# The last step's second LayerNorm, its sum with x and its stores, done by pairs of graphs on two store queues

### What is the reference?

```python
def layernorm(x, gamma, beta): ...   # over the features, with gamma and beta
x0 = x
x = relu(layernorm_without_gamma_beta(x))
for l in range(3):
    scores = leaky(x @ wi[l] + (x @ wj[l]).T + attn_b[l]), masked by adj
    h  = layernorm(x + softmax(scores) @ x, g1[l], beta1[l])
    ff = gelu(h @ W1[l] + b1[l]) @ W2[l] + b2[l]
    x  = layernorm(h + ff, g2[l], beta2[l])        # "LN2"
return x0 + x
```

### What was edited?

In the last step alone, the transposes back go by halves of the features (k outside, graphs inside), and statistics, reciprocal root, centring and scaling go by pairs of graphs. x plus beta2 is formed in `xin` ahead of the residual, and the scaling adds that, so the sum with x has no operation of its own behind it. The stores of graphs 0 and 2 are issued by SyncE, those of 1 and 3 by ScalarE. In every step GpSimd's sum with x for the step before now stands ahead of its last split of G, not behind it.

```diff
@@ -168,6 +168,7 @@
         glo_ready = sem("glo_ready")
         glo_pool = sem("glo_pool")
         w2_done = sem("w2_done")
+        xb_ready = sem("xb_ready")
         ft0_ready = sem("ft0_ready")
         ft_read = sem("ft_read")
         back_ready = sem("back_ready")
@@ -177,7 +178,6 @@
         rs2_steps = sem("rs2_steps")
         x_done = sem("x_done")
         o_ready = sem("o_ready")
-        o_last = sem("o_last")
 
         x_g = x.rearrange("(i q) n d -> i n q d", q=GPI)
         out_g = out.rearrange("(i q) n d -> i n q d", q=GPI)
@@ -281,8 +281,8 @@
                 sp.wait_ge(o_ready, g + 1)
                 sp.dma_start(xin[:, :, :], x_g[g + 1, :, :, :]).then_inc(s_xin, 16)
                 sp.dma_start(out_g[g, :, :, :], xs[:, g, :, :]).then_inc(s_out, 16)
-            for q in range(GPI):
-                sp.wait_ge(o_last, q + 1)
+            for q in range(0, GPI, 2):
+                sp.wait_ge(x_done, GPI * (STEPS - 1) + q + 1)
                 sp.dma_start(out_g[ITEMS - 1, :, q, :], xs[:, ITEMS - 1, q, :]).then_inc(s_out, 16)
             sp.wait_ge(s_out, 16 * (ITEMS - 1 + GPI))
 
@@ -368,12 +368,17 @@
                     split_h(nxt, 1 - p)
                 if input_group(l, i, 4) is not None:
                     rstd(input_group(l, i, 4), mv0, in_mv, ve0, rs0, in_rs)
-                split_g(at(l, i, 0), KH - 1)
                 if prev is not None and layer(l, i, -1) == L - 1:
                     output(prev, group(l, i, -1))
+                split_g(at(l, i, 0), KH - 1)
 
             steps(pool, body)
-            rstd(STEPS - 1, mv2, mv2_done, ve2, rs2, rs2_steps)
+            for b in range(BANKS):
+                two = slice(b * PER, (b + 1) * PER)
+                pool.wait_ge(mv2_done, GPI * (STEPS - 1) + (b + 1) * PER)
+                nc.gpsimd.tensor_tensor(ve2[:, two], mv2[:, two, 1], epsc[:, two], ALU.add).then_inc(rs2_steps, 1)
+                pool.wait_ge(rs2_steps, 2 * (STEPS - 1) + 2 * b + 1)
+                nc.gpsimd.tensor_tensor(rs2[:, two], ve2[:, two], mhalf[:, two], ALU.pow).then_inc(rs2_steps, 1)
 
 
         @block.scalar
@@ -506,6 +511,9 @@
                         w2_hi_part(l + 1, 0, 4)
 
             steps(act, body)
+            for q in range(1, GPI, 2):
+                act.wait_ge(x_done, GPI * (STEPS - 1) + q + 1)
+                nc.scalar.dma_start(out_g[ITEMS - 1, :, q, :], xs[:, ITEMS - 1, q, :]).then_inc(s_out, 16)
 
 
         @block.vector
@@ -773,18 +781,29 @@
 
             steps(dve, body)
             last = STEPS - 1
+            dve.wait_ge(s_xin, 16 * 2 * ITEMS)
+            nc.vector.tensor_tensor(xin[:, :, :], xin[:, :, :],
+                                    be2r[:, L - 1, :].unsqueeze(1).broadcast_to([P, GPI, D]), ALU.add).then_inc(xb_ready, 1)
             residual2(last, last % 2, L - 1)
-            statistics2(last)
-            dve.wait_ge(bn2, GPI * STEPS)
-            aggregate2(last)
-            centre2(last, ITEMS - 1, L - 1)
-            finish2(last, ITEMS - 1, L - 1)
-            dve.wait_ge(s_xin, 16 * 2 * ITEMS)
-
-            for q in range(GPI):
-                dve.wait_ge(x_done, GPI * last + q + 1)
-                nc.vector.tensor_tensor(xs[:, ITEMS - 1, q, :], xs[:, ITEMS - 1, q, :], xin[:, q, :],
-                                        ALU.add).then_inc(o_last, 1)
+            for b in range(BANKS):
+                dve.wait_ge(back_ready, BANKS * last + b + 1)
+                for q in range(b * PER, (b + 1) * PER):
+                    nc.vector.bn_stats(st2[:, q, :], f_of(q)).then_inc(bn2, 1)
+                dve.wait_ge(bn2, GPI * last + (b + 1) * PER)
+                for q in range(b * PER, (b + 1) * PER):
+                    nc.vector.bn_aggr(mv2[:, q, :], st2[:, q, :]).then_inc(mv2_done, 1)
+            dve.wait_ge(xb_ready, 1)
+            for b in range(BANKS):
+                for q in range(b * PER, (b + 1) * PER):
+                    dve.wait_ge(mv2_done, GPI * last + q + 1)
+                    nc.vector.scalar_tensor_tensor(out=xs[:, ITEMS - 1, q, :], in0=f_of(q), scalar=mv2[:, q, 0:1],
+                                                   in1=g2r[:, L - 1, :], op0=ALU.subtract, op1=ALU.mult).then_inc(f_free, 1)
+                dve.wait_ge(rs2_steps, 2 * last + 2 * b + 2)
+                for q in range(b * PER, (b + 1) * PER):
+                    dve.wait_ge(f_free, GPI * last + q + 1)
+                    nc.vector.scalar_tensor_tensor(out=xs[:, ITEMS - 1, q, :], in0=xs[:, ITEMS - 1, q, :],
+                                                   scalar=rs2[:, q:q + 1], in1=xin[:, q, :], op0=ALU.mult,
+                                                   op1=ALU.add).then_inc(x_done, 1)
 
 
         @block.tensor
@@ -898,7 +917,15 @@
             steps(pe, body)
             for c in range(KH - LAG, KH):
                 w2(STEPS - 1, L - 1, c, False)
-            transpose_back(STEPS - 1)
+            for k in range(KD):
+                pe.wait_ge(ft_read, KD * (STEPS - 1) + k + 1)
+                if k == 0:
+                    pe.wait_ge(f_free, GPI * (STEPS - 1))
+                for q in range(GPI):
+                    c0 = (q % PER) * D + k * P
+                    last = nc.tensor.transpose(F[:, q // PER, c0:c0 + P], rT[:, k, q * P:(q + 1) * P], ident[:, :])
+                    if k == KD - 1 and q % PER == PER - 1:
+                        last.then_inc(back_ready, 1)
 
 
 # ---- launch: one core; inputs and outputs as the reference has them ----
```

### Where does the old version spend its time?

The page is one execution under the profiler, slowest core; times in us unless marked ns, Lnnn a source line. Parts: engine busy times, 40 slices in busy tenths (PEclk is TensorE's granted clock), DMA queues, the critical chain, the costliest instruction groups (busy, mean ns, idle before and its releaser), DMA issues.

```text
span 1324.8 us, 22767 instructions
## 1 busy us (share of the span) xinstructions
PE 1276.0 (96%) x5960; PEld 1042.0 (79%) x5960; DVE 1109.8 (84%) x3074; ACT 982.4 (74%) x1758; POOL 491.2 (37%) x539
## 2 busy tenths in 40 slices
PE   1699999999999999999999999999999999999997
PEld 1488888888888878888888888887888888888885
DVE  5789999999988897877787778779898999899845
ACT  3687888788877886777677767787777677767752
POOL 3334334434432333233332333233334433543342
PEclk9699999999999999999999999999999999999999
DMA  6211111011300002000000000000111211121112
GB/s 183 56 41 33 54 35 40 32 55 32 104 9 9 9 22 83 8 8 16 8 8 8 16 8 9 9 17 9 41 40 48 71 40 41 46 71 40 41 32 80
DMA packets 57091, 50.02 MB, mean 38 GB/s; under 512 B 14160, under 2 KB 50000, under 8 KB 57040
## 3 DMA queue, kind: packets, MB, share of 16 engines
q1 hardware_dynamic: 43792, 37.25, 9.1%
q10 hardware_dynamic: 13248, 12.16, 3.1%
HBM read 40.92 MB, written 8.48 MB: 37 GB/s over the span
## 4 chain that ended last, share of the span: by engine, by line
PE 94%; ACT 2%; DVE 2%; issue 1%; DMA 1%; POOL 0%; SPq 0%; ACTq 0%; DVEq 0%
PE FT L855 40%; PE U L837 40%; PE T L812 7%; PE T L821 3%; PE F L868 3%; PE T L805 2%; DMA ab<-in_L_gnn_attn_b_dram 1%; ACT e L394 1%; ACT r L419 0%; DVE junk L526 0%; DVE t L581 0%; ACT L454 0%; ACT L394 0%; ACT Ghi L456 0%; ACT G L454 0%
## 5 line engine op out<-in xcount | busy, mean ns | idle before, releaser
L454 ACT ACTIVATE G<-U,b1c 128x512 f32<-128x512 f32 x384 | 265.7, 692 | 297.0 <-PE U L837 296.4
L618 DVE TENSOR_TENSOR Glo<-G,Ghi 128x512 fp32r<-128x512 f32 x288 | 206.2, 716 | 127.1 <-ACT Ghi L456 119.6
L855 PE MATMUL FT<-Ghi,W2hi 128*128 128x512 f32 x768 | 307.0, 400 | 1.0 <-issue 0.6
L855 PE MATMUL FT<-Glo,W2hi 128*128 128x512 f32 x768 | 304.5, 396 | 0.0
L855 PE MATMUL FT<-Ghi,W2lo 128*128 128x512 f32 x768 | 303.1, 395 | 0.0
L456 ACT ACTIVATE Ghi<-U,b1c 128x512 fp32r<-128x512 f32 x384 | 264.6, 689 | 0.0
L837 PE MATMUL U<-Hhi,W1hi 128*128 128x512 f32 x768 | 259.0, 418 | 0.8 <-ACT Ghi L456 0.5
L837 PE MATMUL U<-Hlo,W1hi 128*128 128x512 f32 x768 | 242.8, 397 | 0.0
L837 PE MATMUL U<-Hhi,W1lo 128*128 128x512 f32 x768 | 242.3, 396 | 0.0
L336 POOL TENSOR_TENSOR Hlo<-hT,Hhi 128x512 fp32r<-128x512 f32 x96 | 139.0, 1462 | 149.9 <-ACT Hhi L429 120.9
L855 PEld LDWEIGHTS FT<-Ghi,W2hi 128*128 128x128 f32 x768 | 144.5, 188 | 35.8 <-issue 3.0
(11 more groups left out here) (59 smaller groups left out, 1756.7 us busy)
## 6 DMA issues: line engine op xcount, KB each, us to landing
xin<-in_x_dram SPq DMA_DIRECT2D x32, 512.0 KB, 3.8
t<-sj_dram ACTq DMA_DIRECT2D x46, 256.0 KB, 3.1
out_dram<-xs SPq DMA_DIRECT2D x15, 512.0 KB, 4.6
adjin<-in_adj_dram SPq DMA_DIRECT2D x16, 256.0 KB, 3.9
W1raw<-in_L_gnn_W_dram SPq DMA_DIRECT2D x3, 1024.0 KB, 7.3
W2raw<-in_L_gnn_W_dram SPq DMA_DIRECT2D x3, 1024.0 KB, 9.7
aw<-in_L_gnn_attn_w_dram SPq DMA_DIRECT2D x1, 768.0 KB, 6.8
sj_dram<-sij ACTq DMA_DIRECT2D x46, 2.0 KB, 1.4
```

The source lines that it names most:

```text
L454: nc.scalar.activation(G[:, c % 2, :], U[:, c % 2, :], ACT.Gelu, bias=b1c[:, l, c:c + 1]).then_inc(gelu_done, 1)
L618: nc.vector.tensor_tensor(Glo[c % 4][:, :], G[:, c % 2, :], Ghi[c % 4][:, :].bitcast(F32), ALU.subtract).then_inc(glo_ready, 1)
L855: last = nc.tensor.matmul(FT[:, k, :], w[:, c, cols], g[:, :], start=(c == 0 and at_ == 0), stop=(c == KH - 1 and at_ == len(pairs) - 1))
```

### How fast was the old version?

| | |
|---|---|
| time, median of 3 | 1326.61 us |
| the profiled execution's own time | 1326.62 us |
| span of its profile | 1324.8 us |
| TensorE matmul busy | 1276.0 us (96%) |
| VectorE busy | 1109.8 us (84%) |
| ScalarE busy | 982.4 us (74%) |
| GpSimd busy | 491.2 us (37%) |
| TensorE's share of the chain that ended last | 94% |

### What did the forecast say?

The prediction took TensorE to bound the kernel up to its last W2 block, with the change acting in the tail behind it. Its terms, 1.43 + 0.25 + 0.4 - 0.2, about 1.9 us, gave 1324.7 us, range 1323.6 to 1325.8.

### Did it help?

Change in run time: -0.15%.

The changed kernel takes 1324.68 us (median of 22 runs, 1322.85 to 1325.34) against 1326.61 us (median of 22 runs, 1324.48 to 1327.53): a ratio of 0.9985 with a 95% interval of 0.9979 to 0.9992, 1.9 us less by the medians. The profiled execution took 1323.73 us, its span is 1321.8 us.

What follows compares the result with a forecast made beforehand.

Steps and rivals of the forecast that it cites:

- TensorE's part doesn't change, only the tail counts: Up to TensorE's last W2 block: nothing in the change shortens it; the change acts in the tail behind it.
- The separate sum, 1.43 us less: VectorE in the tail: the change takes out the separate sum with x, 1.43 us.
- Transposes by halves of the features, about 0.25 us less: Tail: two transposes instead of four stand ahead of the first statistics, about 0.25 of the eight's 1.09 us.
- Work by pairs of graphs costs VectorE 0.2 us: VectorE in the tail: pairs bring more waits inside VectorE, a guessed loss of 0.2 us.
- The reciprocal root was hidden: GpSimd in the tail: its 1.02 us power for the first pair fits under second-pair statistics and first centring.
- The second queue, 0.4 us less: End of the tail: the last store starts at once instead of behind three others, worth 0.4 us.
- x is on chip well before it is needed: Before the tail: GpSimd's sum ends near 1307.5, so x's last load is there well before 1313.7.
- In the other steps of the last layer GpSimd's split is later, within its slack: Last layer's other steps: GpSimd's split comes a microsecond later, within its slack.
- The other side: VectorE's beta2 sum slows GpSimd's last split, delaying TensorE, and the second queue starts late: together 1329.5 us; slower 0.03.
- the main term: VectorE in the tail: taking out the separate sum with x, 1.43 us.

### Why was the prediction right?

The kernel became 1.9 us faster (1326.61 to 1324.68 us), as forecast. The main cause is that the sum with x left VectorE's path behind the last matmul: with the four sums put back alone, the tail, from the start of TensorE's last W2 block to the end of the span, grew by 1.45 us, from 10.21 to 11.66. (Tails are good to 0.05 us; "unrounded" means by the trace's spans in nanoseconds.)

- **TensorE's part doesn't change, only the tail counts.** Right. From the first W1 matmul to the last W2 block TensorE took 1272.18 us before and 1272.64 after, within the spread of all fourteen profiles (1271.67 to 1272.79); the tail went from 12.12 to 10.21 us.
- **The separate sum, 1.43 us less.** Right to 0.1 us: 1.45 us when it was put back (1.38 unrounded), 1.35 of it on VectorE's path.
- **Transposes by halves of the features, about 0.25 us less.** Right: the statistics came 1.94 us behind the residual's start instead of 2.16, and with the transposes graph by graph again the tail was 0.26 us longer (0.21 unrounded).
- **Work by pairs of graphs costs VectorE 0.2 us.** Too high: with all four graphs at once VectorE took 4.98 us from the first statistics to its last result, in pairs 5.09. The tail with four at once was 10.18 us, and unrounded 0.10 us shorter than in pairs, so beside two store queues pairs cost 0.1 us. The reciprocal root was hidden, as said: by pairs it took 0.71 us and ended at 1316.68, ahead of the first scaling at 1317.23; but with four at once it didn't hold up the scaling either.
- **The second queue, 0.4 us less.** The time from VectorE's last result to the end did fall by 0.47 us (2.60 to 2.13), but the queue is only one of the causes. Alone in the kernel before it brought 0.32 us; taken out of the changed kernel it cost 0.12 (0.06 unrounded). The one queue was behind because the separate sums came every 0.34 us and an issue takes about 0.46; without them, and in pairs, the graphs come further apart. With four graphs at once and one queue the tail was 0.27 us longer than with four and two queues.
- **x is on chip well before it is needed.** The load was, at 1310.50 us, but the sum of x and beta2 ended only 0.11 us ahead of the residual, because it took 2.03 us and not 1.22: it waited for GpSimd's split. The step was right with hardly any margin. With GpSimd's old order the residual had to wait for the load, and the kernel took 1331.62 us, slower than before (ratio 1.0044).
- **In the other steps of the last layer GpSimd's split is later, within its slack.** Right, since TensorE didn't move. What the step leaves out is that VectorE waits there too: an operation of 128x4 elements on the attention scores took 2.28 us at 1233.41, under GpSimd's sum, against a median of 0.2. TensorE's stretch, as above, shows no loss from it.
- **The other side: VectorE's sum slows GpSimd's last split.** It went the other way round: the split started first, took 1.29 us as in the kernel before, and VectorE waited.

The parts add up in the profiles: 0.22 us for the halves, 1.33 for the sum (from the first statistics to its last result VectorE took 6.31 us before and 4.98 with four graphs at once and no separate sum), less 0.11 for the pairs, and 0.47 behind VectorE's last result make 1.91 us. The prediction had 0.25, 1.43, less 0.2, and 0.4. The mechanism of the main term was right. That the total came out to the tenth is partly luck: the sum and the pairs were each taken 0.1 us too large and cancel, and the 0.4 us came about although the second queue alone is not its cause.

The profiles differ by 3.0 us, more than the medians. The 1.09 us ahead of the last W2 block came from the head: the first dot products waited until 10.72 us for a small load (attn_b, 1.5 KB) in the profile before and began at 9.25 us in the one after, and the first W1 matmul came 1.55 us earlier; the stretch behind it was 0.46 us longer. With that load taken out of the wait, the kernel before ran in 1323.24 us with its tail unchanged at 12.14 us. In its profile 1.5 us of this is the load; the rest of what the head gained comes from VectorE being ahead of GpSimd in a race for which the kernel sets no order (0.69 us for the first leaky operation instead of 4.34).

### What carries over to other kernels?

Behind the last matmul every operation on the one engine that finishes the result counted here: fold a late addition into an operand that is ready early, and check when that operand's load can start, for a load that comes late cost more (6.8 us of tail here) than the fold brought (about 1.4 us). Gains that shorten the same wait don't add: a second store queue was worth 0.32 us alone and about 0.1 us beside the others. When two profiles differ, cut them at a common instruction first; a third of the difference here was made 1300 us earlier by a load that has nothing to do with the change.

### What did the runs show of the hardware?

- A VectorE operation with two inputs in SBUF waited for a whole GpSimd operation that had started ahead of it: 4.34 us against 0.69 us for the leaky operation on the first scores, under 4.50 us of GpSimd's split of W1; 2.53 against 0.69 us for a split of G under GpSimd's sum of 2.42 us. With VectorE first, the first W1 matmul came 26.7 and 27.0 us behind the first dot products, with GpSimd first 29.4 to 29.8.
- A load of 1.5 KB spread to all partitions landed 8.4 us behind its issue in the profile before and 6.9 us in the one after; loads of 512, 256 and 768 KB stand ahead of it on the same queue. That they cause the delay is not shown.
- In the kernel with x's last load late, TensorE's granted clock was 1.00 up to its last matmul and 0.50 (the 1.2 GHz level) after a gap of 6.5 us; eight transposes took 1.97 us instead of 1.31.
